# When a half's gathers may start, and where POOL issues them: a two-layer gated attention and mixture kernel

## The diff under test

Four things change. First, DVE works out from a half's block count how many stores of each buffer belong to batches with rows (`used`, `stored`, with a rounding by adding and subtracting a large number; a matmul sums the counts), and POOL reads that number into a register and waits for so many stores instead of all. The small product `seen` stands between this wait and the first gather. Second, each gather of half 0 waits for a point of PE's work (`block_point`): points are counted five to a batch, gather i waits for point `GATHERS_AT * 5 + 2 * i + i // 16`, and there are none from batch 94 on. Third, `SOONER` goes from 11 to 13 tiles, with `COMBINE_AT` = 51 + 10t // 3. Fourth, with it `EARLY_GROUPS` goes from 5 to 6: six pairs of tiles have their statistics and deviations among the batches.

```diff
-SOONER = 11
+GATHERS_AT = 44
+SOONER = 13
 EARLY_GROUPS = SOONER // 2
 LATE_RING = 7
-COMBINE_AT = [HRTB + 7 + t * 11 // 3 for t in range(SOONER)]
+COMBINE_AT = [HRTB + 3 + t * 10 // 3 for t in range(SOONER)]
...
                     pe.matmul(w2[0:E0, 4 + h:5 + h], blk[0:E0, B_LE:B_LE + E0], nblk[0:E0, 2, h:h + 1], start=True, stop=True, skip_group_check=True)
+                    pe.matmul(w2[0:1, 8 + h:9 + h], nblk[0:E0, 2, h:h + 1], one[0:E0, 0:1], start=True, stop=True, skip_group_check=True)
...
+                    pairs = NB * YR
+                    dve.tensor_scalar(used[:, h, 0:1], w2[0:1, 8 + h:9 + h], 1.0 / pairs, 0.5 - 0.5 / pairs, ALU.mult, ALU.add).then_inc(s_half, 1)
                     dve.tensor_scalar(work2[0:E0, 0, mine], blk[0:E0, B_ROW:B_AT], w2[0:E0, 4 + h:5 + h], None, ALU.is_ge).then_inc(s_nb, 1)
+                    dve.wait_ge(s_half, h * 4 + 2)
+                    dve.tensor_scalar(used[:, h, 1:2], used[:, h, 0:1], ROUND, None, ALU.add).then_inc(s_half, 1)
+                    dve.wait_ge(s_half, h * 4 + 3)
+                    dve.tensor_scalar(used[:, h, 2:3], used[:, h, 1:2], -ROUND, None, ALU.add).then_inc(s_half, 1)
+                    dve.wait_ge(s_half, h * 4 + 4)
+                    dve.tensor_scalar(stored[:, h:h + 1], used[:, h, 2:3], 16.0, float(h * HRTB // YR * 16), ALU.mult, ALU.add).then_inc(s_half, 1)
...
+            def block_point(q):
+                n, event = SHB + q // 5, q % 5
+                if n + 2 < NBT:
+                    pool.wait_ge(*((b_gu, 2 * n + 3), (b_gu, 2 * n + 4), (b_xt, n + 3), (b_ht, n + 1), (b_y, n))[event])
+
             def gather(i):
...
                 if i % (HTILES * TOPK0) == 0:
+                    pool.wait_ge(s_half, 1 + 4 * (h + 1))
+                    last_used = nc.values_load(stored[:, h:h + 1], engines=(pool.engine,), min_val=16, max_val=STORED[h][0])
+                    for u in range(YR):
+                        pool.wait_ge(s_store[u], last_used)
+                    pool.tensor_tensor(seen[:, h:h + 1], mhalf[:, 0:1], mhalf[:, 0:1], ALU.mult)
                     pool.wait_ge(s_shift, 5 * (h + 1))
-                    for u in range(YR):
-                        pool.wait_ge(s_store[u], STORED[h][u])
...
+                if h == 0:
+                    block_point(GATHERS_AT * 5 + 2 * i + i // 16)
```

More of the change, by code:

```diff
@@ L320, in build @@
         rank = sb("rank", [P, 16])
+        used = sb("used", [1, HALVES, 3])
+        stored = sb("stored", [1, HALVES], I32)
+        seen = sb("seen", [P, HALVES])
         masked = sb("masked", [P, 2 * E0])
```

## The computation

```python
x = x + tanh(g_xattn[0]) * xattn0(layernorm(x), ctx)     # 16 heads, rope, a band of keys
x = x + tanh(g_ffn[0])   * ffn0(layernorm(x))            # 64 routed experts, 8 a token, and shared ones
x = x + tanh(g_xattn[1]) * xattn1(layernorm(x), ctx)
x = x + tanh(g_ffn[1])   * ffn1(layernorm(x))            # 8 experts, 2 a token
```

## Baseline

| | us |
|---|---|
| Median of three timed runs | 1473.32 (1467.35, 1473.32, 1481.7) |
| Profiled execution, its own time | 1459.74 |
| Its span, first to last instruction | 1457.9 |
| PE busy | 1101.0 (76%) |
| DVE busy | 754.7 (52%) |
| ACT busy | 608.3 (42%) |
| POOL busy | 694.7 (48%) |

### Its profile

The page is one execution under the profiler, slowest core; times in us unless marked ns, Lnnn a source line. Parts: engine busy times, 40 slices in busy tenths (PEclk is TensorE's granted clock), DMA queues, the critical chain, the costliest instruction groups (busy, mean ns, idle before and its releaser), DMA issues.

```text
span 1457.9 us, 28552 instructions
## 1 busy us (share of the span) xinstructions
PE 1101.0 (76%) x9014; PEld 939.3 (64%) x9014; DVE 754.7 (52%) x2773; ACT 608.3 (42%) x1505; POOL 694.7 (48%) x767
## 2 busy tenths in 40 slices
PE   4887877775778779955676771688889986789992
PEld 3666665554567768955676671467677765779992
DVE  5586666654556557724343440555666653334363
ACT  3665444432223335523333331454544452546561
POOL 1135555556556650052443437465555466554542
PEclk9998887767879889977888885576755575779996
DMA  7434114211126556643454443222311212222423
GB/s 192 92 101 122 47 50 127 70 36 45 60 91 181 165 172 190 174 118 102 135 139 120 134 135 89 67 82 70 78 48 46 58 38 66 58 61 77 133 76 108
DMA packets 228052, 144.06 MB, mean 99 GB/s; under 512 B 55058, under 2 KB 213186, under 8 KB 227906
## 3 DMA queue, kind: packets, MB, share of 16 engines
q1 hardware_dynamic: 146722, 63.14, 16.3%
q0 software_dynamic: 20992, 43.30, 9.7%
q10 hardware_dynamic: 60192, 35.79, 8.6%
HBM read 78.76 MB, written 64.49 MB: 98 GB/s over the span
## 4 chain that ended last, share of the span: by engine, by line
PE 51%; another core or an unknown queue 17%; DVE 10%; issue 10%; ACT 7%; DMA 2%; POOL 1%; SPq 1%; ACTq 1%; DVEq 0%; POOLq 0%
PE bank L846 7%; PE bank L655 5%; PE bank L642 5%; PE bank L921 4%; PE bank L931 4%; PE bank L872 3%; PE bank L616 3%; PE bank L692 3%; PE bank L823 3%; PE bank L671 2%; DVE x L1742 2%; PE bank L857 2%; PE bank L631 2%; PE bank L726 1%
## 5 line engine op out<-in xcount | busy, mean ns | idle before, releaser
L1827 POOL DMA_INDIRECT expert_rows<-xn2T,slot x256 | 252.1, 985 | 164.2 <-issue 66.4
L846 PE MATMUL bank<-wexp,arena 128*128 x768 | 154.9, 350 | 60.8 <-ACT arena L1104 42.8
L1846 POOL DMA_INDIRECT xn2T<-expert_results,slot x128 | 123.0, 961 | 153.7 <-DMA expert_results<-arena 80.7
L846 PEld LDWEIGHTS bank<-wexp,arena 128*128 128x128 f32 x768 | 127.9, 208 | 70.4 <-issue 69.2
L1611 DVE TENSOR_TENSOR arena<-arena,bank 128x176 f32<-128x176 f32 x224 | 70.7, 334 | 197.3 <-ACT arena L1109 131.9
L872 PE MATMUL bank<-wexp,arena 88*128 x768 | 112.3, 293 | 50.2 <-issue 29.3
L1109 ACT ACTIVATE arena<-bank 128x176 f32<-128x176 f32 x224 | 67.7, 317 | 171.9 <-issue 59.6
L872 PEld LDWEIGHTS bank<-wexp,arena 88*128 88x128 f32 x768 | 102.2, 207 | 55.6 <-issue 55.5
L1003 ACT ACTIVATE work<-bank 128x512 f32<-128x512 f32 x128 | 76.5, 598 | 144.2 <-PE bank L642 113.7
L1868 POOL TENSOR_SCALAR ve<-mv 128x2 f32<-128x2 f32 (+2 forms) x53 | 12.1, 228 | 243.5 <-DVE mv L1720 103.5
L655 PEld LDWEIGHTS bank<-vm,work 128*64 128x64 f32 x2048 | 94.2, 177 | 45.6 <-ACT work L1003 28.6
(11 more groups left out here) (211 smaller groups left out, 2315.2 us busy)
## 6 DMA issues: line engine op xcount, KB each, us to landing
arena<-expert_rows SPq DMA_DIRECT2D x384, 64.0 KB
expert_results<-arena ACTq DMA_DIRECT2D x96, 256.0 KB
arena<-in_ctxT ACTq DMA_DIRECT2D x32, 256.0 KB
expert_rows<-zero SPq DMA_DIRECT2D x96, 64.0 KB
xg<-expert_rows SPq DMA_DIRECT2D x80, 68.0 KB
expert_rows<-xn2T,slot POOLq DMA_INDIRECT x320
wx<-in_mix SPq DMA_DIRECT2D x16, 256.0 KB
late_rows<-expert_results SPq DMA_DIRECT2D x8, 512.0 KB
```

The lines of the kernel that those rows point to most:

```text
L846: mm = pe.matmul(out[:, b * 2 * I0:(b + 1) * 2 * I0], xgT[:, n % 2, 2 * h + b, :], wflat[:, bass.ds(offsets[m][2 * h + b], 2 * I0)], start ...
L1827: pool.indirect_dma_start(xs, bass.IndirectOffsetOnAxis(ap=slot[:, t, k:k + 1], axis=0), xn2all[:, t, :].bitcast(I32), None).then_inc(s_sc ...
L1846: pool.indirect_dma_start(rows[:, k, :].bitcast(I32), None, ys, bass.IndirectOffsetOnAxis(ap=slot[:, t, k:k + 1], axis=0)).then_inc(ready, 16)
```

## A guess before measuring

No engine was full (PE 76%); time was lost where POOL gathers, in the batches and the passage into layer 1. Terms -47.2 - 17.5 - 3.2 + 1 = -66.9 gave a median of 1406.4 us, range 1366 to 1464.

## Measured

The edit saved 4.9% of the run time.

Four runs of the changed kernel gave a median of 1402.29 us (1394.24 to 1407.91), four of the kernel before 1472.64 us (1467.35 to 1481.7): a ratio of 0.9509, 95% interval 0.9462 to 0.9557. The change makes the kernel 4.9% faster; the forecast was 1406.4 us. The profiled execution took 1407.91 us (span 1406.1), against 1459.74 (span 1457.9) before: 51.8 us less. Lines moved by a few: L846 is now L851, L1846 is L1869, L1285 is L1290, L1742 is L1755.

What follows compares the result with a forecast made beforehand.

Steps and rivals of the forecast that it cites:

- Spreading: Batches from 44 on: gathers spaced by points cost 0.53 us each, 52 batches taking 225.2 us in place of 272.4, -47.2.
- a straight line through the scatters' 0.61: Price of spread gathers: 0.61 us each at 2.35 a batch, giving 4.51 us a batch.
- a line through how densely POOL's transfers come: Price of spread gathers: PE's speed falls with transfers per us, settling at 74%, 4.15 us a batch.
- The three gathers that cost nothing: Three gathers from 627.66 us left a batch at 3.05 us; taken as a run's first, whose harm comes later.
- batches don't run evenly at 4.1 to 4.6 us: Sign expected in the changed profile: batches from 44 on run evenly at 4.1 to 4.6 us, clock near 0.86.
- The early start: First gathers: the point in batch 44 sets the start, 22 us before 627.66; alone it gains nothing, making room to spread.
- The passage: Into layer 1: 22 gathers in a row in place of 36, 14 x 1.25 = -17.5 us.
- DVE's first step ended 5 us after the run: Passage into layer 1: basis for the -17.5 us, DVE's wait for its first query bias following the gathers' run.
- The added tiles: Start of layer 1: 16 combines of two tiles move among the batches, a row of 16 becomes 8, -3.2 us.
- A gather costs the same wherever it stands: Rival: batches from 44 on at 1.02 us a gather, sum -7.5, 1465.8 us in all; chance 0.14.
- PE stands still for all of POOL's time: Slower rival: 1.25 us a gather in the batches, +20.6 in all, 1493.9 us; chance 0.07.
- Gathers apart are nearly free: Rival: spread gathers in the batches cost 0.20 us each, sum -107.5, 1365.8 us in all; chance 0.17.

Runs made afterwards that it cites:

- two a batch: Changed kernel with the first half's gathers at exactly two a batch and 11 tiles added among blocks in place of 13: 1388.39 us, ratio 0.9397.
- points without the early start: Kernel before, 11 tiles, each first-half gather waiting for a point of PE's work from 51 batches in: 1410.05 us, ratio 0.9676.
- groups of 8: Changed kernel with gathers let out a tile of 8 at a time, each group at one point, 17 points apart: 1439.11 us, ratio 0.987.
- no points: Changed kernel without the points, each first-half gather going out as soon as POOL is free: 1477.63 us, ratio 1.0112.
- the halves: Two runs, changed kernel without points, gathers of tiles 4 to 15 fetching half the rows or half of each row's length: 1506.43 and 1519.18 us.
- the plain transfers from POOL: Changed kernel without points, each gather of tiles 4 to 15 replaced by one plain 64 KB transfer from POOL's queue: 1380.74 us in one execution.

## Looking back

### Why the prediction was right, point by point

*Spreading (-47.2 forecast, -58.4 measured).* The forecast's 52 batches include the last one. PE's down product of that batch, before and now:

```profile
873.65 2.07 PE L872 MATMUL bank<-wexp,arena 88*128 x8 [3.14 <-issue]
```

```profile
831.48 2.07 PE L877 MATMUL bank<-wexp,arena 88*128 x8 [3.90 <-issue]
```

To its end the stage took 273.4 us before and 215.0 now. The mechanism was right: spreading alone gave most of the gain, and grouping took most of it away at nearly the same rate. The size of the term was off: 0.53 us a gather forecast, 0.38 measured. I took the middle between a straight line through the scatters' 0.61 (4.51 us a batch) and a line through how densely POOL's transfers come (4.15); a batch took 3.98. The straight line is the step that failed, as if each gather had a price of its own. The rate in it was misread too: 2i + i // 16 rises by 2.0625 a gather and not by 2.125, so 2.42 gathers a batch were asked for and not 2.35 (2.47 were measured from batch 46 on). With 2.42 the two lines give 4.56 and 4.24, still further off.

The price doesn't go by the mean rate: with points alone it is dearer than in the changed kernel (0.56 against 0.38) at fewer gathers a batch (2.37 against 2.47). It goes by how many close up. The share of gathers that start within 1.35 us of the one before, counted in POOL's rows from batch 44 to batch 95, and the price are these:

| | share | us a gather |
|---|---|---|
| two a batch | 0.34 | 0.16 |
| the changed kernel | 0.53 | 0.38 |
| points without the early start | 0.64 | 0.56 |
| scatters, before, 417.7 to 545 | 0.64 | 0.61 |
| groups of 8 | 0.75 | 0.90 |
| the kernel before | 0.86 | 1.03 |
| no points | 0.87 | 1.12 |

The three gathers that cost nothing in the earlier trace rows, which I set aside as the first of a run, were the sign of it. And the picture was wrong in one thing: batches don't run evenly at 4.1 to 4.6 us with a clock near 0.86. 13 of the 51 take 3.05 or 3.06, 24 take between 4 and 5, and the clock is 0.98.

*The early start.* "Alone this gains nothing: it makes room to spread" held, and more: alone, with the added tiles, it loses 1.1%; with points, spacing and sums that go with it, it moves the ratio from 0.9676 to 0.9473. What sets the start was misread: not the point in batch 44 but the stores' wait. The first gather comes 6.4 us after the start of batch 44 (624.91 - 618.49), and 6.5 in the run without points.

*The passage (-17.5 forecast, -11.8 measured).* From the end of the last batch's down product to the first query bias it is 26.7 us in place of 38.5. The run shrank as forecast, but the step "DVE's first step ended 5 us after the run" didn't carry over: the run ended at 850.45, L1290 came at 860.28, 9.8 us later, behind the chain of PE and ACT that I had named as late next and priced at nothing. ACT's first link of it now:

```profile
854.61 0.87 ACT L993 ACTIVATE vm<-bank,cst 128x256 f32<-128x256 f32 x2 [10.93 <-remote]
```

It begins 4.2 us after the run's end, and the rest of the chain takes 5.7. Before, the same link (L988) had begun at 898.10, ahead of that run's end at 909.1. To the fourth query bias the forecast's two terms were -20.7, and -14.4 was measured (83.5 to 69.1 us from the end of the last batch's down product).

*The added tiles (-3.2 forecast).* 2.6 us in the changed kernel and 5.1 in the run with 11 tiles, one execution each; the right order, and too small for the whole time to show.

*The rivals.* "A gather costs the same wherever it stands" falls with the runs in groups and at two a batch; that the DMA engines' sharing sets the price falls with the halves. The Trainium skill's rule that the prediction put behind it (DMA: Bandwidth & Descriptors, section "Issuing engines are not separate DMA queues": DMAs that ScalarE, SyncE or GpSimd start run on the same 16 DMA engines, whoever starts them) agrees with the plain transfers from POOL, 0.08 us each; for gathers the trace doesn't agree that this sharing sets the price, since half the bytes cost 1.12, no less than the whole. "PE stands still for all of POOL's time" (1.25) is close to what happens inside a run, 1.07 to 1.12; it doesn't happen between spread gathers. "Gathers apart are nearly free" (0.20) is what two a batch reach, and the changed kernel doesn't.

That the median came within 4.1 us of the forecast is in part luck. From profile to profile -66.9 was forecast and -51.8 measured: the stage gained 11.2 us more than forecast, the passage 5.7 less, and 16.2 us ahead of batch 44 and 4.8 behind the fourth query bias had no term. The medians differ by 70.4: the profiled execution before, 1459.74, was faster than all four timed ones, and the one after, 1407.91, the slowest of its four.

### What to carry to other kernels

An indirect transfer from POOL cost little here as long as POOL paused between two (0.16 us); in long runs each held the batches up by 1.0 to 1.1 us, not far from the 1.25 from one issue to the next. So look in the timeline for runs of them, give each a point of the bottleneck engine's work with more than the issue time between, and start early enough that they fit; fewer bytes or rows in each didn't help. A run that was only moved was mostly paid where it landed.

### What the runs showed of the hardware

I had expected gathers to hold up transfers. What is late in the rows is one engine's signal to another. The timeline of the kernel without points, in its first run of 32 gathers:

```profile
613.18 1.06 PE L877 MATMUL bank<-wexp,arena 88*128 x8
...
615.79 0.60 PE L862 MATMUL bank<-cst,arena 128*88 128x128 f32 x4
...
617.19 0.60 ACT L1122 ACTIVATE arena<-bank 128x512 f32<-128x512 f32 x1 [3.65 <-remote]
...
618.12 1.15 PE L877 MATMUL bank<-wexp,arena 88*128 x8 [1.73 <-issue]
...
621.83 0.34 DVE L1624 TENSOR_TENSOR arena<-arena,bank 128x176 f32<-128x176 f32 x1 [1.80 <-issue]
...
627.92 1.06 PE L828 MATMUL bank<-cst,arena 128*128 128x128 f32 x4
...
631.30 0.69 DVE L1632 COPY arena<-bank 88x512 f32<-88x512 f32 x1 [9.13 <-remote]
...
650.71 0.95 POOL L1867 DMA_INDIRECT xn2T<-expert_results,slot  x1 [0.30 <-issue]
656.49 0.53 ACT L1114 ACTIVATE arena<-bank 128x176 f32<-128x176 f32 x2 [7.80 <-remote]
656.76 0.37 ACTq L1137 DMA_DIRECT2D expert_results<-arena  x1
656.83 0.58 DVE L1624 TENSOR_TENSOR arena<-arena,bank 128x176 f32<-128x176 f32 x2 [22.80 <-ACT arena L1114]
```

DVE's copy L1632 needs the turned hidden rows of PE's L862, done at 616.39 (the profile models the ends of matmuls), and a buffer that L877 of an earlier batch had read by 614.24. DVE was idle from 622.17 and began at 631.30, 14.9 us after PE had ended. PE itself had gone on to later work, at 618.12 and at 627.92, and the trace has the step of the semaphore that L862 raises at 631.28: the work was done and its signal late. Earlier in the run ACT's copy L1122 of what the first L877 had written began 2.95 us after it. 5.8 us after the start of the run's last gather, ACT and DVE start several instructions within half a microsecond. The DMA queues in that run, 628 to 650 us (packets, MB, share of 16 engines), are far from full:

```profile
q0 software_dynamic: 544, 1.12, 20.0%
q10 hardware_dynamic: 509, 0.26, 4.0%
q1 hardware_dynamic: 288, 0.13, 2.1%
```

The same wait, of L1632 for L862, sets the two kinds of transfer apart in batches 50 to 95. With plain transfers all 45 copies began at most 0.04 us after the later of PE's end and DVE's own work before; with gathers without points it was up to 5.0 us, and 0.75 on average.

This would explain why the first gathers of a run cost nothing and why spread ones do little harm: the delay builds up over a run and drains in a pause. That it builds up and drains is argued from these rows, not shown by a run of its own; what in POOL's indirect transfers slows the signals stays open. The runs show that it is neither bytes nor rows, and that plain transfers from the same queue don't do it.
